# Position tables during the linear attention, the final sum inside the last MLP, and the output projection inside the attention's last epilogue

### Which function is being tuned?

```python
x = L0_attn_x                                   # (8, 2048, 1024) fp32
xn = layernorm(x)
x = x + diff_attention(xn) @ Wout.T + fp4_ffn(xn)
xn = layernorm(x)
x = x + linear_attention(xn) + local_stack(xn)

# diff_attention: 16 heads, y = (softmax(s1) - lam*softmax(s2)) @ v, causal, RMS norm per head
# fp4_ffn: inputs and weights rounded to FP4 blocks of 16; silu(gate)*up, then down
# linear_attention: ((xn @ Wtheta.T) @ (xn @ Wphi.T).T) / 32 @ (xn @ Wg.T)
# local_stack, twice: qkv; l2norm; xpos rotary with
q = q * cos * scale + rotate_half(q) * sin * scale
k = k * cos / scale + rotate_half(k) * sin / scale
# windows of 512, softmax, wo; shift, layernorm, w1, a * gelu(g), w2
```

### Which lines change?

The output projection has no stage of its own: 24 of its 32 groups of eight matmuls stand between the steps of the last epilogue, three to a head pair, and eight follow. Its weights come in eight transfers into freed columns of the query buffer. The four quantising parts that followed the attention move into its last four heads. The tables are made during the linear attention: VectorE starts with them, ScalarE does a Sin and an Exp after evictions 10, 24, 32 and 40, and the QKV weights, which share their memory, are loaded after them. Of the final sum, tiles 0 to 7 go between the first products of the last MLP's second half, 8 to 11 between its second products, and 12 to 15 follow. Three barriers go.

```diff
+            late = c == 3 and h >= 12
             if c < 2:
                 out[c, h] = (1, 0)
             elif h % 2:
-                out[c, h] = (1, 1)
+                out[c, h] = (1, 2 if late else 1)
             else:
-                out[c, h] = (c - 1, 0)
+                out[c, h] = (3 if late else c - 1, 0)
...
+        if u == 30:
+            pool_wo(k, k.s_wo, k.s_att)
...
     for p in range(8):
         pe_bc0(k, s, 3, 2 * p)
+        pe_wo(k, k.s_wo, s, 3 * p)
         pe_bc0(k, s, 3, 2 * p + 1)
+        pe_wo(k, k.s_wo, s, 3 * p + 1)
         pe_y0(k, s, 3, p)
+        pe_wo(k, k.s_wo, s, 3 * p + 2)
         pe_ms0(k, s, 3, p)
+    for i in range(24, 32):
+        pe_wo(k, k.s_wo, s, i)
...
         dve_z0(k, s, 3, 2 * p)
+        dve_wo(k, k.s_wo, 3 * p)
         dve_z0(k, s, 3, 2 * p + 1)
+        dve_wo(k, k.s_wo, 3 * p + 1)
         dve_y0(k, s, 3, p)
+        dve_wo(k, k.s_wo, 3 * p + 2)
...
-def pool_wo(k, s):
-    k.ge.dma_start(out=k.WOB, in_=k.h["woT"].rearrange("(a p) o -> p a o", p=128)).then_inc(s.w, 16)
-def pe_wo(k, s):
-    k.te.wait_ge(s.w, 16)
-    for j in range(NT):
-        if j >= 2:
-            k.te.wait_ge(s.add, j - 1)
-        for oc in range(2):
-            for ft in range(8):
-                mm = k.te.matmul(k.psB[:, 2 * (j % 2) + oc, :], k.QP[:, 2 * ft, 128 * j:128 * j + 128],
-                                 k.WOB[:, ft, 512 * oc:512 * oc + 512],
-                                 start=(ft == 0), stop=(ft == 7))
-        mm.then_inc(s.mm, 1)
-def dve_wo(k, s):
-    for j in range(NT):
-        k.ve.wait_ge(s.mm, j + 1)
-        k.ve.wait_ge(k.ld[j % 2], 16 * (j // 2 + 1))
-        for oc in range(2):
-            x = k.XWO[:, j % 2, 512 * oc:512 * oc + 512]
-            add = k.ve.tensor_tensor(x, x, k.psB[:, 2 * (j % 2) + oc, :], op=ALU.add)
-        add.then_inc(s.add, 1)
+    for i in range(24, 32):
+        dve_wo(k, k.s_wo, i)
+def pool_wo(k, s, a):
+    k.ge.wait_ge(a.ew, 16)
+    for ft in range(8):
+        k.ge.dma_start(out=k.QP[:, 2 * ft + 1, 0:1024], in_=k.h["woT"][128 * ft:128 * ft + 128, :]).then_inc(s.w, 16)
+def pe_wo(k, s, a, i):
+    t = k.te
+    j, oc = i // 2, i % 2
+    if i == 0:
+        t.wait_ge(s.w, 128)
+        t.wait_ge(a.ex, len(steps0()))
+    if i >= 4:
+        t.wait_ge(s.add, i - 3)
+    t.wait_ge(a.ew, 8 * (j // 4 + 1))
+    for ft in range(8):
+        mm = t.matmul(k.psA[:, i % 4, :], k.QP[:, 2 * ft, 128 * j:128 * j + 128],
+                      k.QP[:, 2 * ft + 1, 512 * oc:512 * oc + 512], start=(ft == 0), stop=(ft == 7))
+    mm.then_inc(s.mm, 1)
+def dve_wo(k, s, i):
+    j, oc = i // 2, i % 2
+    x = k.XWO[:, j % 2, 512 * oc:512 * oc + 512]
+    k.ve.wait_ge(s.mm, i + 1)
+    k.ve.wait_ge(k.ld[j % 2], 16 * (j // 2 + 1))
+    k.ve.tensor_tensor(x, x, k.psA[:, i % 4, :], op=ALU.add).then_inc(s.add, 1)
...
-def sp_wo(k, s):
+def sp_wo(k, s, a):
+    k.sy.wait_ge(a.pv, len(steps0()))
     sp_wo_load(k, s, 0)
     sp_wo_load(k, s, 1)
     for j in range(NT):
-        k.sy.wait_ge(s.add, j + 1)
+        k.sy.wait_ge(s.add, 2 * j + 2)
...
-def act_lin(k, s):
+def act_lin(k, s, con):
+    act_col1(k, con)
...
+                if n in (10, 24, 32, 40):
+                    act_tab1(k, con, (10, 24, 32, 40).index(n))
...
-    pool_weights(k, k.s_wt, 0)
     g.wait_ge(s.msk, 1)
     g.iota(k.TGc, pattern=[[1, T]], base=0, channel_multiplier=0,
            allow_small_or_imprecise_dtypes=True).then_inc(s.grid, 1)
-def act_con1(k, s):
+    g.wait_ge(s.tab, 1)
+    pool_wqkv(k, k.s_wt, 0)
+def act_col1(k, s):
     e = k.se
     e.wait_ge(s.col, 1)
     e.activation(k.INVF, k.INVF, AF.Exp)
     e.activation(k.LNBc, k.LNBc, AF.Ln).then_inc(s.act, 1)
-    for i in range(4):
-        e.wait_ge(s.arg, 2 * i + 1)
-        e.activation(k.REDc, k.REDc, AF.Sin).then_inc(s.act, 1)
-        e.wait_ge(s.arg, 2 * i + 2)
-        e.activation(k.ARGc, k.ARGc, AF.Exp).then_inc(s.act, 1)
+def act_tab1(k, s, i):
+    e = k.se
+    e.wait_ge(s.arg, 2 * i + 1)
+    e.activation(k.REDc, k.REDc, AF.Sin).then_inc(s.act, 1)
+    e.wait_ge(s.arg, 2 * i + 2)
+    e.activation(k.ARGc, k.ARGc, AF.Exp).then_inc(s.act, 1)
...
+    v.drain().then_inc(s.tab, 1)
...
+def pool_wqkv(k, s, l):
+    w = k.h["wqkv"][l].rearrange("(a p) o -> p a o", p=128)
+    for c in range(3):
+        k.ge.dma_start(out=k.WQKV[:, :, 512 * c:512 * c + 512],
+                       in_=w[:, :, 512 * c:512 * c + 512]).then_inc(s.wq[c], 16)
...
+        if l == 1 and h == 1 and hc >= 4 and hc % 2 == 0 and hc < 20:
+            pe_fin(k, k.s_fin, hc // 2 - 2)
...
+            if m == 48:
+                t.wait_ge(k.s_fin.add, 8)
...
+            if m >= 57 and m % 2:
+                pe_fin(k, k.s_fin, 8 + (m - 57) // 2)
...
+            if l == 1 and h == 1 and tc and hc >= 5 and hc % 2 and hc < 21:
+                dve_fin(k, k.s_fin, (hc - 5) // 2)
...
-def pe_fin(k, s):
-    for j in range(NT):
-        if j >= 4:
-            k.te.wait_ge(s.add, j - 3)
-        for ft in range(8):
-            mm = k.te.transpose(k.psA[:, j % 4, :].bitcast(BF16)[:, 128 * ft:128 * ft + 128],
-                                k.X[:, ft, 2 + 128 * j:130 + 128 * j], k.idb[:])
-        mm.then_inc(s.tp, 1)
+            if m >= 58 and m % 2 == 0:
+                dve_fin(k, k.s_fin, 8 + (m - 58) // 2)
+def fin_bank(k, j):
+    return (k.psB if j < 8 else k.psA)[:, j % 4, :].bitcast(BF16)
+def pe_fin(k, s, j):
+    t = k.te
+    t.wait_ge(k.s_mlp.dn, 48 if j < 8 else 56 if j < 12 else 64)
+    if j >= 4:
+        t.wait_ge(s.add, j - 3)
+    if j in (8, 9, 10, 11):
+        t.wait_ge(k.s_mlp.ah, 176)
+    for ft in range(8):
+        mm = t.transpose(fin_bank(k, j)[:, 128 * ft:128 * ft + 128], k.X[:, ft, 2 + 128 * j:130 + 128 * j], k.idb[:])
+    mm.then_inc(s.tp, 1)
+def sp_fin_load(k, s, j):
+    if j >= 4:
+        k.sy.wait_ge(s.st[j % 4], 16 * (j // 4 + 8))
+    k.sy.dma_start(out=k.XO[:, j % 4, :], in_=k.x1r[:, j, :]).then_inc(s.ld[j % 4], 16)
 def sp_fin(k, s):
     sy = k.sy
+    for j in range(4):
+        sp_fin_load(k, s, j)
     for j in range(NT):
-        if j >= 4:
-            sy.wait_ge(s.st[j % 4], 16 * (j // 4))
-        sy.dma_start(out=k.XO[:, j % 4, :], in_=k.x1r[:, j, :]).then_inc(s.ld[j % 4], 16)
-        if j >= 3:
-            sp_fin_store(k, s, j - 3)
-    for j in range(NT - 3, NT):
-        sp_fin_store(k, s, j)
+        sy.wait_ge(s.add, j + 1)
+        sy.dma_start(out=k.outr[:, j, :], in_=k.XO[:, j % 4, :]).then_inc(s.st[j % 4], 16)
+        if 2 <= j and j + 2 < NT:
+            sp_fin_load(k, s, j + 2)
     for b in range(4):
-        sy.wait_ge(s.st[b], 16 * 4)
-def sp_fin_store(k, s, j):
-    k.sy.wait_ge(s.add, j + 1)
-    k.sy.dma_start(out=k.outr[:, j, :], in_=k.XO[:, j % 4, :]).then_inc(s.st[j % 4], 16)
-def dve_fin(k, s):
-    for j in range(NT):
-        k.ve.wait_ge(s.ld[j % 4], 16 * (j // 4 + 5))
-        k.ve.wait_ge(s.tp, j + 1)
-        k.ve.tensor_tensor(k.XO[:, j % 4, :], k.XO[:, j % 4, :], k.psA[:, j % 4, :].bitcast(BF16),
-                           op=ALU.add).then_inc(s.add, 1)
+        sy.wait_ge(s.st[b], 16 * 12)
+def dve_fin(k, s, j):
+    k.ve.wait_ge(s.ld[j % 4], 16 * (j // 4 + 5))
+    k.ve.wait_ge(s.tp, j + 1)
+    k.ve.tensor_tensor(k.XO[:, j % 4, :], k.XO[:, j % 4, :], fin_bank(k, j), op=ALU.add).then_inc(s.add, 1)
...
-    pe_wo(k, k.s_wo)
+    pe_ffn(k, k.s_ffn)
     k.meet(t, 5)
-    pe_ffn(k, k.s_ffn)
+    pe_ln(k, k.s_ln, 1)
     k.meet(t, 6)
-    pe_ln(k, k.s_ln, 1)
+    pe_lin(k, k.s_lin)
     k.meet(t, 7)
-    pe_lin(k, k.s_lin)
-    k.meet(t, 8)
-    k.meet(t, 9)
     for l in range(2):
         pe_qkv1(k, k.s_qkv1, k.s_wt, l)
-        k.meet(t, 10 + 3 * l)
+        k.meet(t, 8 + 3 * l)
         pe_loc(k, k.s_loc, l)
-        k.meet(t, 11 + 3 * l)
+        k.meet(t, 9 + 3 * l)
         pe_mlp(k, k.s_mlp, k.s_wt, l)
-        k.meet(t, 12 + 3 * l)
-    pe_fin(k, k.s_fin)
+        if l == 0:
+            k.meet(t, 10)
+    for j in range(12, NT):
+        pe_fin(k, k.s_fin, j)
...
+    dve_con1(k, k.s_con1)
+    dve_lin(k, k.s_lin)
...
+    for j in range(11, NT):
+        dve_fin(k, k.s_fin, j)
...
+    pool_con1(k, k.s_con1)
...
+    pool_weights(k, k.s_wt, 0)
     pool_w2(k, k.s_wt, 0)
...
+    sp_wo(k, k.s_wo, k.s_att)
...
+    k.XWO = k.KP[:, 0:2, :].rearrange("p a b -> p (a b)").bitcast(F32).rearrange("p (a b) -> p a b", a=2)
...
-    k.CQ, k.SQ, k.CK, k.SK = (ar.bf(T) for _ in range(4))
+    tables = ar.bf(4, T)
+    k.CQ, k.SQ, k.CK, k.SK = (tables[:, i, :] for i in range(4))
+    k.XO = tables.rearrange("p a b -> p (a b)").bitcast(F32).rearrange("p (a b) -> p a b", a=4)
...
+    k.TGc, k.ARGc, k.REDc = k.qA[:, 0:T], k.qB[:, 0:T], k.qC[:, 0:T]
```

(110 more changed lines are left out.)

### Where does the old version spend its time?

How to read it: one execution, slowest core, us unless ns; L and a number is a source line. 1 busy time by engine, 2 the same in 40 slices (tenths; PEclk the granted TensorE clock), 3 DMA queues, 4 the chain that set the end, 5 groups by cost and what they waited for, 6 DMA issues and landing times.

```text
span 4358.2 us, 53408 instructions; the slowest of 8 cores (4314.3 to 4358.2 us)
## 1 busy us (share of the span) xinstructions
PE 3390.2 (78%) x17549; PEld 1433.8 (33%) x17784; DVE 2153.1 (49%) x3027; ACT 1729.3 (40%) x2620; POOL 346.4 (8%) x219
## 2 busy tenths in 40 slices
PE   1977888889954788789561688879996788799993
PEld 1422222222211333344320244434442345344441
DVE  6676767665542488841315567721121667621212
ACT  3755667676640233310411566441110655520110
POOL 1011111111101012110000000000000000000000
PEclk8956757655557899999785878889998977899996
DMA  3332333333204410022425200023244000042314
GB/s 89 57 102 90 108 108 120 111 118 109 95 22 119 142 59 20 22 76 102 121 69 124 54 1 1 7 48 63 39 77 74 1 1 1 10 69 39 63 25 154
DMA packets 143343, 295.43 MB, mean 68 GB/s; under 512 B 13672, under 2 KB 79464, under 8 KB 138728
## 3 DMA queue, kind: packets, MB, share of 16 engines
q1 hardware_dynamic: 111704, 217.56, 15.6%
q0 software_dynamic: 31376, 74.46, 10.2%
HBM read 292.10 MB, written 68.94 MB: 83 GB/s over the span
## 4 chain that ended last, share of the span: by engine, by line
PE 57%; DVE 12%; ACT 9%; issue 8%; DMA 7%; DVEq 4%; ACTq 2%; SPq 1%; POOLq 1%; POOL 0%; another core or an unknown queue 0%; PEldq 0%
PE psA L1695 14%; PE psB L1716 7%; PE psB L739 5%; PE psA L718 5%; PE psB L742 4%; PE psA L1066 4%; DMA x_s<-ARENA 4%; PE psB L1583 2%; DVEq L1169 2%; PE psB L1239 2%; PE psA L1549 2%; ACT ARENA L823 1%; PE psA L722 1%; DMA out<-ARENA 1%; DVE stats L1635 1%
## 5 line engine op out<-in xcount | busy, mean ns | idle before, releaser
L823 ACT ACTIVATE ARENA<-psA 128x1024 bf16<-128x1024 f32 (+3 forms) x640 | 558.9, 895 | 330.5 <-PE psA L718 172.7
L1695 PE MATMUL psA<-QBUF,ARENA 128*128 128x512 bf16 x2758 | 609.0, 380 | 24.0 <-DVE ARENA L1830 20.9
L1695 PEld LDWEIGHTS psA<-QBUF,ARENA 128*128 128x128 bf16 x2816 | 276.4, 98 | 356.8 <-issue 27.5
L1039 PE MATMUL psA<-ARENA 128*128 128x512 bf16 (+1 forms) x1503 | 321.8, 366 | 91.0 <-DVE QBUF L1139 82.5
L739 PE MATMUL psB<-ARENA 128*64 128x512 bf16 (+3 forms) x1280 | 332.3, 516 | 62.3 <-ACT ARENA L797 50.3
L1830 DVE SCALAR_TENSOR_TENSOR ARENA<-psA,B1AC,ARENA 128x512 bf16<-128x512 f32 x176 | 131.9, 751 | 494.4 <-ACT ARENA L1782 494.4
L1782 ACT ACTIVATE ARENA<-psA,B1GC 128x512 bf16<-128x512 f32 x176 | 120.8, 687 | 633.5 <-PE psA L1695 633.5
L718 PE MATMUL psA<-ARENA 33*128 33x512 bf16 (+3 forms) x1280 | 313.3, 485 | 40.8 <-ACT ARENA L823 31.8
L742 PE MATMUL psB<-ARENA,ONESL 128*64 128x512 bf16 (+3 forms) x1280 | 326.9, 508 | 0.0
L1716 PE MATMUL psB<-ARENA 128*128 128x512 bf16 x1380 | 303.1, 379 | 1.5
L1609 ACT ACTIVATE ARENA<-psA,stats 128x640 bf16<-128x640 f32 (+4 forms) x256 | 186.3, 728 | 191.8 <-DVE stats L1635 185.6
(11 more groups left out here) (300 smaller groups left out, 5057.2 us busy)
## 6 DMA issues: line engine op xcount, KB each, us to landing
ARENA<-w POOLq DMA_DIRECT2D x88, 512.0 KB, 5.2
QBUF<-wfp SPq DMA_DIRECT2D x34, 1024.0 KB, 8.6
ARENA<-x_s SPq DMA_DIRECT2D x48, 512.0 KB, 4.8
ARENA<-qr_s SPq DMA_DIRECT2D x136, 128.0 KB, 2.6
wq_s<-ARENA SPq DMA_DIRECT2D x34, 512.0 KB, 2.6
ARENA<-x_in SPq DMA_DIRECT2D x32, 512.0 KB, 5.6
x_s<-ARENA SPq DMA_DIRECT2D x32, 512.0 KB, 5.4
ARENA<-w POOLq DMA_DIRECT2D x2, 5632.0 KB, 32.1
```

The lines of the kernel that those rows point to most:

```text
L823: e.activation(k.U0[:, i % 4, :, off:512], k.psA[:, b:b + 2, off:512], AF.Exp).then_inc(s.ex, 1)
L1039: mm = t.matmul(k.psA[:, 2 * (n % 2) + kind, 0:w], k.XQF[:, ic, 128 * j:128 * j + 128], k.WF[:, g % 2, kind, ic, 0:w], start=(ic == 0), st ...
L1695: mm = t.matmul(k.psA[:, 2 * (st % 2) + ag, :], k.W1S[:, n % 4, ag, ic, :], k.XH[:, ic, c:c + 512], start=(ic == 0), stop=(ic == 7))
```

### What were the times without the change?

| what | value |
|---|---|
| median of 3 runs (lowest, highest) | 4372.0 us (4356.21, 4525.34) |
| the profiled execution's own time | 4359.72 us |
| its span on the slowest core | 4358.2 us |
| TensorE matmul busy | 3390.2 us (78%) |
| VectorE busy | 2153.1 us (49%) |
| ScalarE busy | 1729.3 us (40%) |
| chain that ended last | PE 57%, DVE 12%, ACT 9%, issue 8%, DMA 7% |

### What was expected?

The prediction took three stretches around the change to be latency, not work. Savings of 85 (output projection), 61 (tables) and 49 us (final sum) made 195 off 4372, so 4177 us, range 4130 to 4245.

### Faster or slower?

Faster: a run takes 4.7% less time than it did.

The changed kernel takes 4160.6 us against 4368.84 us (medians of four runs each): ratio 0.9531, 95% interval 0.9503 to 0.9559, so 4.7% faster. The profiled execution took 4160.64 us, its span on the slowest core, core 4 again, is 4159.1 us.

What follows compares the result with a forecast made beforehand.

Steps and rivals of the forecast that it cites:

- Output projection: Last attention epilogue and output projection: groups fill waits, pair 8.5 to 11 us, end near 1372 against 1463; net 85 us saved.
- the moved parts: Last four attention heads: the four quantising parts added there cost perhaps 5 us.
- Tables: Table stage: its 84 us vanish, less 13 us on PE and 10 us for QKV weights; net minus 61 us.
- 13 us of stalls: Linear attention's projections: VectorE and ScalarE take 18 us a table, eight groups 14 us, so engines wait; 13 us on PE.
- the mismatch of 18 against 14 us: Linear attention's projections: a table takes VectorE and ScalarE 18 us together while eight projection groups pass in 14 us.
- The forecast's other charge: End of the linear attention: QKV weights load beside its last adds and stores, where DMA is already busy; 10 us.
- Final sum: End of kernel: twelve tiles move into the last MLP, four remain, 25 us instead of 85, transposes cost 11; net minus 49 us.
- 11 for their transposes: Last MLP: the twelve tiles' 96 transposes, at about 0.11 us each, cost 11 us.
- The danger named: Last MLP: transposes break its dense run, clock falls to about 0.6, 313 us becomes some 520, kernel 4385; slower by over 2% 0.01.

### Why was the prediction right, and where its terms were off?

The forecast of 4177 us, within 4130 to 4245, held: 4160.6 us measured. **The main cause of the gain is that latency which nothing overlapped was taken off the path in three places, while the engines' work stayed the same**: 99 us between the last attention chunk and the feed-forward, 56 around the rotary tables, 61 at the end, out of 209 us in the mean of the cores' spans. The feed-forward and layer norm between them, which are not changed, took 669.3 us before and 670.0 after, so the gain is not a general change of speed.

**Output projection: forecast 85 us, measured 99.** The mechanism was right. The forecast said that projection groups would fill the waits of the epilogue's chain and stretch a head pair from 8.5 to 11 us; it became 10.07 us, 7 us less over eight pairs. Putting all groups behind the epilogue again cost 61.4 us: alone, the projection goes at the pace of its loads and stores, 6.3 us a tile on two buffers, where its matmuls need 3.5 us. Under the epilogue both fit. The other 35 us were not overlap at all. The last quantising parts, put back on the path, cost 20.8 us; the weights, asked for only at the end of the attention, cost 14.1 us (before, that transfer took 14.9 us from issue to landing, right in the gap). The forecast charged the moved parts 5 us in the last four heads; the attention took 1234.7 us with them and 1234.9 without, so that cost does not show (unchanged, this part varies by up to 8 us from kernel to kernel).

**Tables: forecast 61 us, measured 56, partly by luck.** The stage went, as said: 80.8 us in the mean of the cores, 84 in the forecast. The forecast put 13 us of stalls on the linear attention's projections, because a table takes VectorE and ScalarE 18 us while eight groups of matmuls pass in 14: the stretch from the first projection to the second product grew by 24.6 us, to 110.8. This step was mis-sized, and the runs show why. With ScalarE's four pairs of functions placed later, where VectorE's arguments are ready, that stretch fell by 12.4 us to 98.4 (8.9 net, as the next stretch grew by 3.5). In the changed kernel ScalarE waits for VectorE 12.9 us in all, and with the later places 0.5. But only some 4.5 us of these waits, at the second to fourth pair, are the mismatch of 18 against 14 us that the forecast saw. The other 8.3 us stand at the first pair, because VectorE starts the tables late (the last section shows what held it). The other 12.3 us remain with the pairs at the later places: each pair holds ScalarE for some 6.4 us (the first from 2067.91 to 2074.35) in which it evicts nothing, and the chain shows PE going on only after it. The forecast's other charge, 10 us for QKV weights loading beside the stage's last adds and stores, fell away: the weights were asked for at 2133.3 us and were in before that phase began at 2168, and the phase took 92.8 us against 93.2. So a charge that did not come made up for one that was too small: 23 us charged in all, 24.6 measured. A delay elsewhere was not charged: the 1 KB transfer of constants for the QKV stage (QKC) now starts with weight transfers for the local layers just ahead of it and takes 11.64 us on the chain instead of 6.89, and the first QKV stage is 3.5 us longer in the mean of the cores. That the one causes the other no run isolates.

**Final sum: forecast 49 us, measured 61.** The forecast had 60 us from doing twelve tiles early (a tail of 25 us instead of 85), less 11 for their transposes. The transposes cost 5.5 us, 0.45 us a tile (first line): the forecast took 0.11 us each from the old tail, where the granted clock was 0.53, and in the MLP it is 1.00.

```profile
4111.37 0.45 PE psA L1890 x8
...
4143.68 4.76 DMA ARENA<-x_s
...
4150.32 4.41 DMA ARENA<-x_s
```

After the last product two load rounds remain (second and third line), as forecast, in 19.5 us. What the forecast did not see is what the old 85 us were made of. It read the 5.7 us a tile as the cost of loads and stores. It was the cost of a queue that waits, in front of every store, for the store before it. With all sixteen tiles behind the MLP, but the new order of the queue, the tail was 55.5 us; with the old order put back as well it was 79.0; before it was 85.8. Taken back in this order, the early tiles bring 36.0 of the 66.3 us that the tail lost, the order of the queue 23.5, and the loads ahead and the missing barrier 6.8. The shares depend on the order of taking back: early tiles with the old queue were not run, and by an estimate from these rows (four tiles at 5.6 us, 22 us) they would have left a tail not much longer than 19.5. The Trainium skill, DMA: Bandwidth & Descriptors, section Two DMAs through the same engine are not ordered, says that descriptors of one queue of a DMA engine start in order but are pipelined, and that what orders transfers is the issuer's wait on a semaphore. The two traces agree: 5.6 us a tile with the wait between two stores, 3.8 us (7.65 over two) without it.

**The danger named, a clock drop in the last MLP, did not come.** The granted clock stayed at 1.00 with the transposes inside (312.65 of 313 us busy). Of the 8 us by which the earlier local layers grew, 3.5 are the QKV start; the rest is within what that part varies by between kernels that do not differ in it (the stretch from the first window attention to the first product of the first MLP ranged from 307.5 to 313.4 us), and stays unexplained.

### What carries over to other kernels?

Look for stretches in which no engine and no queue is busy for most of the time, and ask which independent work could run under them: an epilogue that is a chain of short steps took 24 groups of eight matmuls, and twelve tiles of loads and stores, for 1.5 us a step of 8.5. When work is put on a second engine's queue, count two costs apart: that it may arrive before its input, and that nothing else leaves that engine while it runs. When a tail goes at one transfer per landing, read the order of waits in the issuing queue before moving any work; here, with all sixteen tiles at the end, the order alone took the tail from 79.0 to 55.5 us. The changed kernel still has such a stretch: in the linear attention's last adds (2168 to 2260 us) store follows store, 6.0 us a tile, with PE busy 26 of 92 us. It was not tried there.

### What did the runs show of the hardware that was not expected?

A GpSimd drain behind weight transfers lasted until they had landed. In the changed kernel the two short iotas end at 2036.8 us and the drain after them lets VectorE go at 2054.98; the third of the weight transfers issued just ahead was issued at 2035.43 and took 19.3 us to land, so to 2054.7. On all eight cores VectorE's next step starts some 0.3 us after that landing, while the landing takes from 19.3 to 23.1 us. Before, with the same iotas and no transfer ahead of the drain, VectorE went on within a microsecond.

```profile
2033.61 0.96 POOL ARENA L1229
2034.57 20.32 POOLq L1336
```

These are two steps of the changed kernel's chain: the tables start 18 us later than VectorE could have. That is more than the 8.3 us that ScalarE waits at its first pair, so by an estimate from these rows that wait would go if the drain came ahead of the transfers. That was not tried.

PE's clock rose with the work put beside the chain: 0.50 in the bare epilogue, before and again with the projection put behind it, 0.85 with the groups inside, so the epilogue's own matmuls became shorter too (the one on line 773 takes 0.38 us, its counterpart before 0.58). How much of a pair's small growth is owed to the clock was not separated from the overlap.
